# An encoder layer with a mixture of experts on eight cores: the routing table by matmul instead of by scattered stores, and another split of the weight loads

## The chip, the cores and the metric

The kernel runs on the 8 cores of one Trainium2 chip, each core on its own 2048 tokens of 16384, with no exchange between cores. A core has TensorE (matmul), VectorE, ScalarE, GpSimd and SyncE, and 16 DMA engines that move data between HBM and SBUF. The metric is the device time of the slowest core in microseconds (us).

## The reference, cut to what matters

One layer: windowed attention, a residual sum with a layer norm, a mixture of experts beside a shared expert, and a second residual sum with a layer norm. The change touches the second part and one load of the first.

```python
# x: 2048 tokens of a core x 1024; attention over a window of 17 keys per head, 16 heads of 64
x = layernorm(x + attention(x))
logits = x @ Wr + expert_bias                     # 8 experts
top_v, top_i = top_k(logits, 2); probs = softmax(top_v)
h = silu(x @ Wg[e]) * (x @ Wu[e])                 # 1024 -> 512, for each chosen expert e
out = sum over the two chosen e of probs * (h @ Wd[e])
out = out + (silu(x @ Sg) * (x @ Su)) @ Sd        # shared expert, 1024 -> 1024 -> 1024
x = layernorm(x + out)
```

## The kernel before, in words

Each engine has a program of its own (`prog_sync`, `prog_tensor`, `prog_vector`, `prog_scalar`, `prog_gpsimd`), written out in order by hand; semaphores join them. Nothing is reordered by a planner: an engine that waits holds everything behind it.

**Attention, 27 steps** (`for s in range(NS)`). In a step TensorE projects queries and keys for 20 steps, computes scores of tile s-4, and transposes and applies the attention of tile s-6. The band of 17 scores per row is cut out by a trip through HBM: SyncE stores the scores (`scdram<-sw`, L501), loads the band (`band<-scdram`, L525) and a table of key scales (`rkb<-ktdram`, `load_table`, L487), VectorE does the softmax (L1198 to L1225), SyncE scatters the probabilities into a zeroed wide form (`awdram<-prb`, L512) and loads that (`wide<-awdram`, L534) for TensorE's transposes (L776). At each fourth step `load_table` stands behind the load of `wide` (L538 to L540), since its table is only just written.

GpSimd, beside its arithmetic, copies weights in HBM from fp32 to bf16 (`precast`, L1920): gate and up weights of experts 4 to 7 into `wgbdram`, seven down weights into `wdbdram`, 15 copies of 1 MB (bf16), one a step from step 5 on. A DMA that casts is issued by GpSimd; plain ones by SyncE.

**The shared expert's first half** (`shared`, L835) fills TensorE's gaps from step 21 on: 32 pieces, each with eight matmuls on `SG` (L851) and eight on `SU` (L859), a SiLU on ScalarE (L1684) and a product on VectorE (L1281), stored to `hsdram` by SyncE (L482). 24 pieces (`NFILL`) lie in steps 21 to 26, eight behind them. `SG` and `SU` are cast-loaded by GpSimd at step 20 (L1965 to L1969), in the place where the query and key weights lay.

**Routing.** VectorE picks two experts per token (`pick`), TensorE counts ranks within each expert (`ranks`), VectorE turns them into addresses (`addresses`). GpSimd then scatters (token number, probability) pairs of 8 bytes into a table in HBM (`scatters`, L1937): 24 indirect stores of 128 pairs in step 24, eight after the attention (`NFILL + 1` on). It waits until all have landed, gathers the table by one indirect load (L2004), VectorE and two small matmuls transpose it (`blocks`, `table`, L957), and `toki` and `probs` give for each of 39 tiles of 128 rows the token and its weight.

**Experts.** For each tile GpSimd gathers 128 rows (`gather_rows`, L1989; three buffers, so gather t waits for TensorE's transposes of tile t-3, `rows_turn`), and TensorE does `rows_turn(t)`, then `gate_up(t-1)` (L991: 16 matmuls on weights in `wall` picked by a register), then `hidden_turn(t-2)`. `gate_up(t)` for t below 8 waits until expert t has landed. Expert 0 is cast-loaded by GpSimd in step 23, experts 1 to 3 after the attention (`load_expert`, L1931), experts 4 to 7 are copies loaded by SyncE (`load_copy`, L568), 6 and 7 after the last shared piece, whose weights lie in their place. Then come the down projections (`down`), stored to `ydram`, and the shared down projection with the gathers of both results (`shared_down`, `gather_y`).

The functions that the diff touches, with the profile's line numbers:

## Time and profile before

| | |
|---|---|
| time, median of 3 runs | 1210.0 us (1206.31 to 1250.41) |
| profiled execution | 1205.71 us, span 1204.2 us on the slowest core |
| spans of the 8 cores | 1179.6 to 1204.2 us |
| TensorE busy | 855.4 us (71% of the span) |
| VectorE, ScalarE, GpSimd busy | 448.2, 333.3, 324.8 us |
| moved by DMA | 190.39 MB, mean 158 GB/s |
| shares of the chain that ended last | PE 40%, DMA 23%, DVE 10%, issue 8%, POOL 8% |
| matmuls L851 and L859 (shared gate and up) | 256 each, 407 and 394 ns each |
| matmuls L987 (experts) | 624 and 264 and 48, 383 ns each in the gate and up stage |

In the views, PE is TensorE, PEld its weight load, DVE is VectorE, ACT is ScalarE, POOL is GpSimd, SP is SyncE, and SPq or POOLq the DMA issues of an engine. Times are us from the start of the span. A chain is followed back from the last instruction to what released it; "another core or an unknown queue" stands where the profile has no releaser. The granted clock is a share of TensorE's full 2.4 GHz.

### The profile page before, as it was taken

Reading aid. Unit: us, or ns where it says so; the run is one execution under the profiler, and the core shown is the slowest. Engines: PE = TensorE matmul, PEld = TensorE weight load, DVE = VectorE, ACT = ScalarE, POOL = GpSimd, SP = SyncE. Lnnn points to the kernel's source line nnn. Section 1 sums busy time; section 2 is a strip of 40 time slices with the busy share of each in tenths; the row PEclk is TensorE's granted clock in tenths of the full one; section 3 lists DMA queues with packets and bytes.
Section 4 is the critical chain, followed back from the end, with each engine's and each line's share of the span. In section 5 each row is a group of like instructions: output and inputs, shape, how many; then the busy total and the mean of one; then the engine's idle time right before and its main releaser. Section 6 shows DMA issues by size and latency. Waiting matters only on the chain.

```text
span 1204.2 us, 19167 instructions; the slowest of 8 cores (1179.6 to 1204.2 us)
## 1 busy us (share of the span) xinstructions
PE 855.4 (71%) x5755; PEld 450.2 (37%) x5755; DVE 448.2 (37%) x924; ACT 333.3 (28%) x601; POOL 324.8 (27%) x444
## 2 busy tenths in 40 slices
PE   2975877898887588638892981059999875976650
PEld 1542443554445355314440430025555432432220
DVE  2213555654655364435530350013323212423333
ACT  0231332445433233413210310002222222313223
POOL 3012122312322132323025030112222000038885
PEclk9987888988987778769996996569999997998785
DMA  9998887876986799696260489942222988887884
GB/s 168 164 168 136 139 145 128 181 156 140 157 172 110 129 151 148 157 172 139 70 135 1 92 216 116 184 111 63 63 70 65 263 212 299 315 280 215 282 266 144
DMA packets 122968, 190.39 MB, mean 158 GB/s; under 512 B 76211, under 2 KB 86067, under 8 KB 118536
## 3 DMA queue, kind: packets, MB, share of 16 engines
q1 hardware_dynamic: 103224, 117.77, 39.0%
q0 software_dynamic: 19648, 71.39, 33.5%
q8 instruction: 54, 0.88, 0.3%
q14 instruction: 42, 0.34, 0.2%
HBM read 168.02 MB, written 81.27 MB: 207 GB/s over the span
## 4 chain that ended last, share of the span: by engine, by line
PE 40%; DMA 23%; DVE 10%; issue 8%; POOL 8%; ACT 4%; SPq 3%; another core or an unknown queue 2%; DVEq 1%; ACTq 0%; POOLq 0%
PE ps L987 14%; PE ps L655 5%; DMA ydram<-yb 4%; DMA tabdram<-ent_sb,adr 4%; PE ps L666 4%; DMA awdram<-prb 3%; DMA xg<-xbdram,toki 3%; PE ps L678 3%; DVE bden L1218 3%; PE ps L859 3%; PE ps L851 3%; DMA rkb<-ktdram 2%; DMA scdram<-sw 2%; POOL XT L2039 2%
## 5 line engine op out<-in xcount | busy, mean ns | idle before, releaser
L987 PE MATMUL ps<-wall,xgT 128*128 x624 | 143.2, 383 | 0.2
L1073 PE MATMUL ps<-SD,hs 128*128 128x512 bf16 x256 | 71.2, 444 | 38.6 <-DVE xs L1537 20.9
L851 PE MATMUL ps<-XT,SG 128*128 128x512 bf16 x256 | 66.5, 407 | 29.4 <-DMA SU<-Su 17.9
L987 PEld LDWEIGHTS ps<-wall,xgT 128*128 128x128 bf16 x624 | 60.0, 99 | 66.7 <-issue 3.7
L655 PE MATMUL ps<-XT,WQ 128*128 128x448 bf16 (+1 forms) x320 | 73.1, 382 | 14.7 <-DMA WK<-Wk 14.7
L655 PE MATMUL ps<-XT,WK 128*128 128x464 bf16 (+1 forms) x320 | 82.3, 413 | 0.0
L666 PE MATMUL ps<-WV,XT 128*128 128x512 bf16 x304 | 79.3, 410 | 0.0
L987 PE MATMUL ps<-wall,XT 128*128 x264 | 63.1, 398 | 21.7 <-DVE yb L1522 19.2
L1755 ACT ACTIVATE sil<-ps 128x512 f32<-128x512 f32 x39 | 23.3, 597 | 198.3 <-PE ps L987 198.3
L859 PE MATMUL ps<-XT,SU 128*128 128x512 bf16 x256 | 63.8, 394 | 16.1 <-issue 10.7
L1992 POOL DMA_INDIRECT xg<-xbdram,toki x39 | 37.0, 948 | 138.6 <-PE ps L968 126.0
L1509 DVE TENSOR_TENSOR hb<-sil,ps 128x512 bf16<-128x512 f32 x39 | 26.8, 687 | 115.8 <-ACT sil L1755 115.8
L776 PE MATMUL ps<-sb_ident,wide 112*128 112x112 bf16 (+1 forms) x304 | 25.4, 238 | 57.2 <-DVE att L1174 53.8
L1281 DVE TENSOR_TENSOR hsb<-sil,ps 128x512 bf16<-128x512 f32 x32 | 22.0, 686 | 111.0 <-PE ps L859 67.9
L678 PE MATMUL ps<-WO,XT 128*128 128x512 bf16 x256 | 60.2, 379 | 0.0
L1073 PEld LDWEIGHTS ps<-SD,hs 128*128 128x128 bf16 x256 | 27.6, 111 | 82.0 <-issue 62.8
L1198 DVE TENSOR_TENSOR band<-band,rkb 112x272 f32<-112x272 f32 (+1 forms) x19 | 17.0, 895 | 107.6 <-DMA rkb<-ktdram 59.6
L1630 ACT ACTIVATE kr<-ps 128x464 bf16<-128x464 f32 (+1 forms) x40 | 21.0, 526 | 126.7 <-PE ps L655 126.6
L1684 ACT ACTIVATE sil<-ps 128x512 f32<-128x512 f32 x32 | 19.1, 598 | 130.3 <-PE ps L851 96.3
L1522 DVE TENSOR_SCALAR yb<-ps,probs 128x512 f32<-128x512 f32 x39 | 29.3, 750 | 67.6 <-DMA ydram<-yb 45.0
L1917 POOL TENSOR_SCALAR ust<-ust 128x1 f32<-128x1 f32 x16 | 4.4, 276 | 168.4 <-DVE ust L1252 168.3
L1630 ACT ACTIVATE vr<-ps 128x512 bf16<-128x512 f32 x38 | 22.7, 597 | 96.1 <-PE ps L666 96.1
(244 smaller groups left out, 1591.6 us busy)
## 6 DMA issues: line engine op xcount, KB each, us to landing
ydram<-yb SPq DMA_DIRECT2D x39, 512.0 KB, 3.8
scdram<-sw SPq DMA_DIRECT2D x36, 448.0 KB, 10.7
xr<-x SPq DMA_DIRECT2D x16, 512.0 KB, 8.1
x1dram<-xr SPq DMA_DIRECT2D x16, 512.0 KB, 6.8
wall<-wgbdram SPq DMA_DIRECT2D x4, 2048.0 KB
wide<-awdram SPq DMA_DIRECT2D x18, 448.0 KB, 5.6
wdbdram<-Wd POOLq DMA_DIRECT2D x7, 1024.0 KB, 14.0
wall<-wdbdram SPq DMA_DIRECT2D x7, 1024.0 KB
```

Of the source, the lines that this page charges most:

```text
L655: ins = pe.matmul(pP[use % 2][:, 0:w], W[:, 1024 * c + 128 * k:1024 * c + 128 * k + 128], xt(k, col, w), start=k == 0, stop=k == 7)
L666: ins = pe.matmul(pP[use % 2][:], xt(k, TQ * i, 128), WV[:, 1024 * k + 512 * gi:1024 * k + 512 * gi + 512], start=k == 0, stop=k == 7)
L678: ins = pe.matmul(pP[use % 2][:], xt(k, 128 * m, 128), WO[:, 1024 * k + 512 * gi:1024 * k + 512 * gi + 512], start=k == 0, stop=k == 7)
L851: ins = pe.matmul(g[:], SG[:, 1024 * f + 128 * c: 1024 * f + 128 * c + 128], xt(c, 512 * tb, 512), start=c == 0, stop=c == 7)
L859: ins = pe.matmul(u[:], SU[:, 1024 * f + 128 * c: 1024 * f + 128 * c + 128], xt(c, 512 * tb, 512), start=c == 0, stop=c == 7)
L987: ins = pe.matmul(out, lhsT, w.bitcast(BF16), start=first, stop=last)
L1073: ins = pe.matmul(b[z][:], hs[:, TOK * c + 128 * m: TOK * c + 128 * m + 128], SD[:, 1024 * c + 512 * z: 1024 * c + 512 * z + 512], start=c ...
L1218: chain(v.reciprocal(b3(bden, n), b3(bden, n)))
L1509: v.tensor_tensor(hb[t % 2][:], sil[t % 2][:], pairs[t % 2][1][:], ALU.mult).then_inc(v_h, 1)
L1522: v.tensor_scalar(yb[t % 3][:, 512:1024], pairs[(t + 2) % 3][1][:], probs[:, t:t + 1], None, ALU.mult).then_inc(v_y, 1)
L1630: a.activation(dst, src[:, 0:w], AF.Silu).then_inc(a_P, 1)
L1992: q.indirect_dma_start(out=xg[t % 3][:], out_offset=None, in_=xb_dram, in_offset=bass.IndirectOffsetOnAxis(ap=toki[:, t:t + 1], axis=0)).t ...
```

## The change

Five things are done together.

1. The table in HBM and all scatters are gone. VectorE writes for each of the 32 halves of token tiles a one-hot matrix of the place within a tile (`Rh`, in `places`) and, against the 39 tiles, an equality with products by tile number, by row number (ScalarE) and by three bf16 parts of the weight (`Vh`; VectorE and GpSimd). 32 matmuls of 195 columns at shared piece 30 sum them to the table, read by `table`.
2. `precast` copies the shared gate and up weights first (4 copies, `sgbdram`), then experts 1 to 3 (6) and the down weights (7): 17 copies, two of them added to steps 11 and 14.
3. SyncE loads `SG` and `SU` as two plain loads of 2 MB at the top of step 20, ahead of that step's score stores.
4. SyncE loads expert 1 once the last output projection is done and experts 2 and 3 after the attention; GpSimd cast-loads experts 4 to 7 between the gathers of rows, after gathers 2, 5, 8 and 11, and the first down weight after gather 14.
5. At each fourth step `load_table` is moved ahead of the load of `wide`.

The diff, cut to its core; sizes, semaphore names and host tables are left out:

```diff
             for s in range(NS):
                 i4, i5 = at_tile(s, 4), at_tile(s, 5)
+                if s == 20:
+                    sp.wait_ge(m_pre0, 64)
+                    sp.wait_ge(p_P, P_USE[("k", 39)] + 1)
+                    sp.dma_start(out=SG[:], in_=sgb_dram[0]).then_inc(m_sg, 16)
+                    sp.dma_start(out=SU[:], in_=sgb_dram[1]).then_inc(m_sg, 16)
                 if i4 is not None:
                     n = nq(i4)
                     for w in range(2):
...
                                  ).then_inc(m_g[i4 % 2], 16)
+                if i4 is not None and i4 % 4 == 0:
+                    sp.wait_ge(m_kt[(i4 // 4) % 2], 16 * (i4 // 8 + 1))
+                    load_table(i4)
                 if i5 is not None:
                     n = nq(i5)
                     sp.wait_ge(m_sca, 16 * (i5 + 1))
...
-                if i4 is not None and i4 % 4 == 0:
-                    sp.wait_ge(m_kt[(i4 // 4) % 2], 16 * (i4 // 8 + 1))
-                    load_table(i4)
...
                 sp.dma_start(out=wall[:, at:at + 8192],
-                             in_=wgb_dram[e - 4]).then_inc(m_e[e], 32)
-
+                             in_=wgb_dram[e - 1]).then_inc(m_e[e], 32)
+
+
+
+            sp.wait_ge(m_pre, 16 * 13)
+            sp.wait_ge(p_P, NP)
+            load_copy(1)
             attention_left(sp)
-            sp.dma_start(out=idf[0:ET, :], in_=idf_h).then_inc(m_rc, 16)
-
-            sp.wait_ge(m_pre, 16 * 15)
-            for e in (4, 5):
+            for e in (2, 3):
                 load_copy(e)
             for k in range(NFILL, 32):
                 store_hidden(k)
-            sp.wait_ge(p_shu, 32)
-            for e in (6, 7):
-                load_copy(e)
...
                         sp.dma_start(out=wall[:, at:at + 4096],
                                      in_=wdb_dram[d - 1]).then_inc(
-                                         m_wd if d < 4 else m_e[d], 16)
+                                         m_wd if d < 4 else m_wd4, 16)
...
-                if tb == 0 and f % 4 == 0:
-                    pe.wait_ge(m_sg[f // 4], 64)
+                if k == 0:
+                    pe.wait_ge(m_sg, 32)
...
             for k in range(NFILL, 32):
                 shared(k)
-                if k == NFILL + 1:
+                if k == NFILL:
                     ranks(1)
-
-            pe.wait_ge(v_route, 4)
-            pe.wait_ge(m_rc, 64)
-            pe.wait_ge(a_shs, 32)
-            pe.matmul(pST[:, 0:ET], tf39[0:ET, 0:128], idf[0:ET, :],
-                      start=True, stop=True)
-            pe.matmul(pST[:, ET:2 * ET], tf39[0:ET, 128:256], idf[0:ET, :],
-                      start=True, stop=True).then_inc(p_rank, 1)
-
+                if k == NFILL + TAB:
+
+
+                    pe.wait_ge(v_place, 2)
+                    pe.wait_ge(v_prod, 2)
+                    pe.wait_ge(a_prod, 1)
+                    pe.wait_ge(g_prod, 1)
+                    for j in range(32):
+                        ins = pe.matmul(pS[0][:, 0:5 * ET],
+                                        Rh[:, 128 * j:128 * j + 128],
+                                        view(Vh, ET * j, [[32 * ET, 5], [1, ET]]),
+                                        start=j == 0, stop=j == 31)
+                    ins.then_inc(p_rank, 1)
...
                 elif t == 1:
-                    pe.wait_ge(v_route, 1)
+                    pe.wait_ge(v_route, 3)
...
-            def probabilities(b):
-                m0, nm = (0, RB) if b == 0 else (RB, NTT - RB)
-                v.wait_ge(a_pr, b + 1)
-                v.tensor_scalar(view(entf, 4 * m0 + 1, [[4, nm], [1, 1]]),
-                                view(rs1, 64 + m0, [[1, nm], [1, 1]]), 0.5, 0.5,
-                                ALU.mult, ALU.add)
-                v.tensor_scalar(view(entf, 4 * m0 + 3, [[4, nm], [1, 1]]),
-                                view(rs1, 64 + m0, [[1, nm], [1, 1]]), -0.5, 0.5,
-                                ALU.mult, ALU.add).then_inc(v_ent, 1)
-
-            def addresses(b):
+            def places(b):
...
-                v.reduce_sum(rs1[:, 80:80 + nm], tmp, AX.X)
-                chain(v.reduce_sum(rs2[:, 0:nm], tmp2, AX.X))
-                v.tensor_copy(adr[:, m0:m0 + nm], rs1[:, 80:80 + nm])
-                v.tensor_copy(adr[:, 16 + m0:16 + m0 + nm],
-                              rs2[:, 0:nm]).then_inc(v_adr, 1)
+                v.reduce_sum(plc[:, m0:m0 + nm], tmp, AX.X)
+                chain(v.reduce_sum(plc[:, 16 + m0:16 + m0 + nm], tmp2, AX.X))
+                full = view(rt2b, 0, [[15 * nm, 2], [15, nm], [1, 15]])
+                p2, c2, r2 = (view(t, m0, [[16, 2], [1, nm]])
+                              for t in (plc, cc, rr))
+                chain(v.tensor_tensor(full, view(plc, m0, [[16, 2], [1, nm], [0, 15]]),
+                                      view(rc, 8, [[0, 2], [0, nm], [1, 15]]),
+                                      ALU.is_ge))
+                chain(v.reduce_sum(r2, full, AX.X))
+                chain(v.tensor_scalar(c2, r2, 128.0, None, ALU.mult))
+                chain(v.tensor_tensor(r2, p2, c2, ALU.subtract))
+                if b == 0:
+                    v.wait_ge(p_S, 4 * NAT)
+                for k in range(2):
+                    for m in range(m0, m0 + nm):
+                        j = 16 * k + m
+                        ins = v.tensor_scalar(Rh[:, 128 * j:128 * j + 128],
+                                              ub[:, 256:384], rr[:, j:j + 1], None,
+                                              ALU.is_equal)
+                ins.then_inc(v_place, 1)
...
-            def slot_numbers():
+            def vh(n, k=None):
+
+                return view(Vh, 32 * ET * n, [[16 * ET, 2], [ET, 16], [1, ET]])
+
+            def tile_rows():
...
-            def blocks():
-
-                v.wait_ge(m_blk, 16)
-                v.wait_ge(v_route, 2)
...
+                v.tensor_tensor(slots[:], cc[:], rr[:], ALU.add).then_inc(v_route, 1)
+                v.tensor_tensor(vh(5), view(cc, 0, [[16, 2], [1, 16], [0, ET]]),
+                                view(rc, 87, [[0, 2], [0, 16], [1, ET]]),
+                                ALU.is_equal).then_inc(v_prod, 1)
+
+            def products():
+
+                v.wait_ge(v_prod, 1)
+                v.tensor_tensor(vh(1), vh(5),
+                                view(rc, 87, [[0, 2], [1, 16], [0, ET]]), ALU.mult)
+                v.wait_ge(g_parts, 1)
+                v.tensor_tensor(vh(2), vh(5),
+                                view(wb, 0, [[16, 2], [1, 16], [0, ET]]), ALU.mult)
+                v.tensor_tensor(vh(3), vh(5),
+                                view(wb, 32, [[16, 2], [1, 16], [0, ET]]),
+                                ALU.mult).then_inc(v_prod, 1)
 
             def table():
                 v.wait_ge(p_rank, 3)
-                v.tensor_copy(toki[:], pST[:, 0:ET])
-                v.tensor_copy(probs[:], pST[:, ET:2 * ET]).then_inc(v_route, 1)
+                chain(v.tensor_copy(tcp[:], pS[0][:, 0:5 * ET]))
+                v.tensor_tensor(toki[:], tcp[:, 0:ET], tcp[:, ET:2 * ET],
+                                ALU.add).then_inc(v_route, 1)
+                chain(v.tensor_tensor(probs[:], tcp[:, 3 * ET:4 * ET],
+                                      tcp[:, 4 * ET:5 * ET], ALU.add))
+                v.tensor_tensor(probs[:], probs[:], tcp[:, 2 * ET:3 * ET],
+                                ALU.add).then_inc(v_route, 1)
...
                 if s == 24:
-                    probabilities(0)
-                    addresses(0)
+                    places(0)
...
             for k in range(NFILL, 32):
                 shared_hidden(k)
+                if k == NFILL:
+                    places(1)
                 if k == NFILL + 1:
-                    probabilities(1)
-                    addresses(1)
+                    tiles_of_experts()
+                    tile_rows()
                 if k == NFILL + 2:
-                    tiles_of_experts()
+                    products()
                 if k == NFILL + 3:
                     experts_of_tiles()
-                if k == NFILL + 4:
-                    slot_numbers()
-            blocks()
-            table()
+                if k == NFILL + TAB:
+                    table()
...
                 if k == NFILL:
                     first_weight(1)
+                if k == NFILL + 1:
+
+                    a.wait_ge(v_prod, 1)
+                    a.activation(Vh[:, 0:32 * ET], Vh[:, 160 * ET:192 * ET], AF.Copy,
+                                 scale=rc[:, 149:150]).then_inc(a_prod, 1)
...
             def precast(n):
 
-                if n < 8:
-                    e, z = 4 + n // 2, n % 2
-                    src, dst = (Wg_h, Wu_h)[z][e], bass.AP(
-                        wgb_dram.tensor, (n // 2) * 128 * 8192 + 4096 * z,
+
+                if n < 4:
+                    q.dma_start(out=bass.AP(sgb_dram.tensor,
+                                            (n // 2) * 128 * 8192 + 4096 * (n % 2),
+                                            [[8192, 128], [1, 4096]]),
+                                in_=(Sg_h, Su_h)[n // 2][:, 4096 * (n % 2):
+                                                         4096 * (n % 2) + 4096]
+                                ).then_inc(m_pre0, 16)
+                    return
+                n -= 4
+                if n < 6:
+                    e, z = n // 2, n % 2
+                    src, dst = (Wg_h, Wu_h)[z][e + 1], bass.AP(
+                        wgb_dram.tensor, e * 128 * 8192 + 4096 * z,
                         [[8192, 128], [1, 4096]])
                 else:
-                    src, dst = Wd_h[n - 7], wdb_dram[n - 8]
+                    src, dst = Wd_h[n - 5], wdb_dram[n - 6]
                 q.dma_start(out=dst, in_=src).then_inc(m_pre, 16)
...
-            def scatters(b):
-
-                q.wait_ge(v_ent, b + 1)
-                q.wait_ge(v_adr, b + 1)
-                for m in (range(RB) if b == 0 else range(RB, NTT)):
-                    for k in range(2):
-                        q.indirect_dma_start(
-                            out=tab_dram,
-                            out_offset=bass.IndirectOffsetOnAxis(
-                                ap=adr[:, 16 * k + m:16 * k + m + 1], axis=0),
-                            in_=ent[:, 4 * m + 2 * k:4 * m + 2 * k + 2],
-                            in_offset=None).then_inc(m_sct, 16)
+            def weight_parts():
+
...
+                gchain(q.tensor_copy(wb[:, 0:32], wts[:]))
+                gchain(q.tensor_tensor(wdf[:], wts[:], wb[:, 0:32], ALU.subtract))
+                gchain(q.tensor_copy(wb[:, 32:64], wdf[:]))
+                gchain(q.tensor_tensor(wdf[:], wdf[:], wb[:, 32:64], ALU.subtract))
+                q.tensor_copy(wb[:, 64:96], wdf[:]).then_inc(g_parts, 1)
+                q.wait_ge(v_prod, 1)
+                q.wait_ge(g_parts, 1)
+                q.tensor_tensor(view(Vh, 128 * ET, [[16 * ET, 2], [ET, 16], [1, ET]]),
+                                view(Vh, 160 * ET, [[16 * ET, 2], [ET, 16], [1, ET]]),
+                                view(wb, 64, [[16, 2], [1, 16], [0, ET]]),
+                                ALU.mult).then_inc(g_prod, 1)
...
                 if 5 <= s < 20:
                     precast(s - 5)
+                if s in (11, 14):
+                    precast(15 + (s - 11) // 3)
...
-                if s == 20:
-                    q.wait_ge(p_P, P_USE[("k", 39)] + 1)
-                    for j in range(4):
-                        load_w(SG, Sg_h, j, m_sg[j // 2])
-                        load_w(SU, Su_h, j, m_sg[j // 2])
                 if s == 23:
                     q.wait_ge(p_P, P_USE[("v", 2 * NAT - 1)] + 1)
                     load_expert(0)
-                if s == 24:
-                    q.wait_ge(m_tab0, 16)
-                    scatters(0)
...
             attention_left(q)
-            load_expert(1)
-            load_expert(2)
-            scatters(1)
-            q.wait_ge(m_sct, 16 * 32)
-            q.wait_ge(v_route, 1)
-            q.indirect_dma_start(
-                out=tb39[0:ET, :], out_offset=None,
-                in_=bass.AP(tab_dram.tensor, 0, [[256, 128], [1, 256]]),
-                in_offset=bass.IndirectOffsetOnAxis(ap=row39[0:ET, :], axis=0)
-            ).then_inc(m_blk, 16)
-            load_expert(3)
-            q.dma_start(out=wall[:, 0:4096], in_=Wd_h[0]).then_inc(m_wd0, 16)
-            q.wait_ge(v_route, 5)
-            q.wait_ge(m_zero, 64)
+            weight_parts()
+            q.wait_ge(v_route, 3)
             for t in range(ET):
                 gather_rows(t)
+
+                if t == 8:
+                    q.wait_ge(p_shu, 32)
+                if t in (2, 5, 8, 11):
+                    load_expert({2: 4, 5: 5, 8: 6, 11: 7}[t])
+                if t == 14:
+                    q.dma_start(out=wall[:, 0:4096], in_=Wd_h[0]).then_inc(m_wd0, 16)
```

## Rows read from the trace of the kernel before

**Rows 1.** busy time of each engine by stretch (from, to, length, then busy us)

```profile
629.00:660.00 31.00, 10.09 (x38) 3.62 (x36) 2.90 (x7) 2.29 (x5) 19.34 (x22) 0.71 0.04 1
...
703.00:798.00 95.00, 25.19 (x149) 12.15 (x146) 14.27 (x49) 3.58 (x6) 14.64 (x16) 0.67 1.00 167
```

**Rows 2.** the chain that ended last, in order: start, us, what

```profile
635.84 23.56 another core or an unknown queue
...
714.93 48.16 DMA tabdram<-ent_sb,adr
...
775.46 19.53 DMA xg<-xbdram,toki
798.17 5.82 PE ps L987 x16
...
833.30 3.45 PE ps L987 x16
```

**Rows 3.** landing of row gathers, first 760 to 800, then 800 to 930

```profile
DMA to landing us min/median/max: 3.5/18.2/18.8
...
DMA to landing us min/median/max: 3.2/3.3/4.3
```

**Rows 4.** timeline of POOL: start, us, engine, line, what, idle before

```profile
512.14 0.68 POOL L1816 DMA_DIRECT2D SG<-Sg  x1
...
623.12 1.08 POOL L1943 DMA_INDIRECT tabdram<-ent_sb,adr  x1 [24.90 <-DVE adr L1348]
...
651.69 0.96 POOL L1943 DMA_INDIRECT tabdram<-ent_sb,adr  x1 [0.27 <-issue]
...
766.12 0.58 POOL L2010 DMA_DIRECT2D wall<-Wd  x1
```

**Rows 5.** timeline of SP's queue, one softmax step

```profile
290.44 0.32 SPq L525 DMA_DIRECT2D band<-scdram  x1
...
293.24 0.37 SPq L487 DMA_DIRECT2D rkb<-ktdram  x1
```

**Rows 6.** DMA issues: KB each, median us to landing

```profile
wdbdram<-Wd POOLq DMA_DIRECT2D x7, 1024.0 KB, 14.0
...
hs<-hsdram SPq DMA_DIRECT2D x1, 4096.0 KB, 18.3
```

**Rows 7.** timeline of PE, first shared step

```profile
533.22 3.46 PE L851 MATMUL ps<-XT,SG 128*128 128x512 bf16 x8 [17.93 <-DMA SU<-Su]
```

**Rows 8.** timeline of SP's queue, steps 20 and 21

```profile
492.81 2.34 SPq L501 DMA_DIRECT2D scdram<-sw  x2
...
521.25 21.19 SPq L487 DMA_DIRECT2D rkb<-ktdram  x1
```

**Rows 9.** timeline of PE, both sides of the hole

```profile
634.95 1.89 PE L851 MATMUL ps<-XT,SG 128*128 128x512 bf16 x8 [1.32 <-ACT sil L1684]
...
660.28 3.57 PE L851 MATMUL ps<-XT,SG 128*128 128x512 bf16 x8 [9.18 <-ACT sil L1684]
```

**Rows 10.** timeline of PE, first and last of the last eight shared steps

```profile
695.32 1.90 PE L851 MATMUL ps<-XT,SG 128*128 128x512 bf16 x8
...
728.24 1.89 PE L859 MATMUL ps<-XT,SU 128*128 128x512 bf16 x8 [2.18 <-DVE hsb L1281]
```

**Rows 11.** timeline of DVE, a large and a small operation

```profile
688.63 1.23 DVE L1267 TENSOR_TENSOR xlo<-xr,xhi 128x1024 bf16<-128x1024 f32 x1 [1.47 <-POOL xhi L1866]
...
704.65 0.19 DVE L1345 TENSOR_REDUCE rs<-rt 128x4 f32<-128x32 f32 x1
```

**Rows 12.** DMA issues from 597 to 625, the first expert's halves

```profile
wall<-Wg POOLq DMA_DIRECT2D x1, 1024.0 KB, 12.3
...
wall<-Wu POOLq DMA_DIRECT2D x1, 1024.0 KB, 19.1
```

**Rows 13.** DMA queues from 622 to 660: packets, MB, share of 16 engines

```profile
q14 instruction: 2, 0.02, 1.8%
```

**Rows 14.** landing of all loads into wall

```profile
DMA to landing us min/median/max: 12.3/22.3/41.5
```

141 lines of the change are left out of this document (61 added, 80 removed).

## The prediction

> **What bounds the kernel now.** I read the busy time by stretch first, to find where TensorE is not at work. Its dense stretches cannot be changed by this edit; two holes can. In 629 to 660 us it is busy 10.1 of 31 us at a granted clock of 0.71, and in 703 to 798 us 25.2 of 95 us [rows 1]. The chain of waits then names what ends last in each hole: between 635.8 and 659.4 a releaser that the profile does not know, and from 714.9 the scatter of the routing table (48.2 us), its read-back and the first gather of token rows (19.5 us), until the first expert matmul at 798.2 [rows 2]. The gather itself is no slow operation: it lands in 3.3 us in the expert stage and in 18.2 us here [rows 3], because it stands in GpSimd's DMA queue behind the expert loads issued just before it, the last at 766.1 [rows 4]. From 798 on TensorE is full until the loads of the down weights; nothing there changes except which expert weights are still missing.
>
> The profiled execution took 1205.7 us (span 1204.2); the median shown is 1210.0, so 4.3 us go on top of a sum made in this trace.
>
> **The change, part by part.**
>
> *Table order in the softmax steps.* At every fourth step the load of `rkb` moves ahead of the wait for the probability scatter. In the step at 290 us SyncE issued `band` at 290.4 and `rkb` at 293.2 [rows 5]; the second now follows the first by 0.4 us, so 2.4 us are won. Three such steps give at most 7, none if the step is held elsewhere; I take 5.
>
> *Two more copies to bf16.* There are 17 instead of 15, two steps carry two. One lands 14.0 us after its issue [rows 6], beside score stores and band loads of the same step. All of both on the path would be 28 us, none 0; most of a copy runs beside TensorE work, so nearer to none: I take 6 lost.
>
> *Shared gate and up weights.* Now GpSimd issues eight cast loads from 512.1 [rows 4], TensorE waits 17.9 us for them until 533.2 [rows 7], and SyncE's issue of `rkb` is held 21.2 us at 521.3 [rows 8]. After the change SyncE issues two 2 MB loads ahead of its score stores at 492.8 [rows 8]. The nearest row is one plain 4 MB load on that queue, 18.3 us [rows 6], so both have landed near 512. Behind them in the same queue stand step 20's score stores, the probability store, `band`, `rkb` and `wide`. They land about 512, 513, 518, 518 and 519, so the softmax of tile 16 comes later than now; in return the 21 us hold one step on is gone. TensorE's next transposes need `wide` at 519; it resumes there instead of 533: 14 us won. If the loads take 10 us longer, it is 4; if the late scores hold the chain further, 10 are lost; if they land at once, 18 won.
>
> *The scatters.* 24 indirect stores occupy GpSimd from 623.1 to 652.7 [rows 4]. They go, with the eight later ones. In the hole TensorE ran one gate half at 635.0, and the next after the long wait at 660.3 [rows 9]. The first ends at 636.8; with its up half (1.7) the next would start at 638.6: 21.7 us. What follows runs at the lower clock, 3.6 us for eight matmuls where 1.9 is usual [rows 9, 10]: 3 more, 24.7 in all. Against it VectorE now writes 24 one-hot blocks there. No row has this form; between the 0.19 us of a small reduction and the 1.23 us of a 128x1024 operation [rows 11], nearest the small end for 128 columns of bf16, I take 0.19: 4.6 us. Net 20, with bounds of -5 (the hole stays) and 25.
>
> *The routing tail.* The last eight shared steps ran from 695.3 to 730.1, 34.8 us [rows 10], of which 27.6 are matmuls at 3.45 a step. VectorE's work between them grows: three one-hot products and an equality over 128x1248, each 1.2 times the 1.23 us operation [rows 11], so 6, eight one-hot blocks 1.5, less the address arithmetic that falls away. VectorE gates the next up half, and ScalarE's product waits for the equality with the next SiLU queued behind it, about 5 us; against that the waits on slow stores behind 10 MB of loads shrink. So I leave the 34.8, and add 3 for 32 table matmuls of 195 columns and 1 for the rest. GpSimd's product lies beside this. The table comes one step before the end, so token numbers are ready near 730.5, the first gather lands 4.3 later (issue 1.0, landing 3.3 [rows 3]), and after two transposes and a copy the first expert matmul starts near 737.5: 61 us before 798.2. Cover for the scatter is no longer needed; what is late next are the weights.
>
> *Experts 4 to 7.* Before, they were bf16 copies on SyncE, there in time: eight tiles take 35.1 us from 798.2 to 833.3 [rows 2]. Now they are casts on GpSimd, issued after gathers 2, 5, 8 and 11, and gather t waits for row transpose t-3. Tile t waits for expert t. The row for one expert is the first one: its halves land 12.3 and 19.1 us after issue beside other loads [rows 12], so I take 16 from issue for one alone, and 13.5 each in a run, twice the 6.8 between the halves. Expert 4 is issued at 735, due at tile 4, in time; but gather 3 stands behind it in the queue and is due at tile 2: 5 us. Expert 5 is issued about 744, behind it: tile 5 nearly waits. Expert 6 follows transpose 5, two tiles ahead of its use, and lands near 780 where tile 6 could start at 771.5: 8.5. Expert 7 follows transpose 8, which stands right before tile 7 itself: a bare load, 17. Three restarts at the lower clock cost up to 2.4 each (5.82 against 3.45 for 16 matmuls [rows 2]); I count 4.5. Together 35 lost, so tile 8 starts near 807.5, not 833.3.
>
> The Trainium skill, DMA: Bandwidth & Descriptors, section Anatomy of one DMA, fits a GpSimd DMA as 2.0 us plus its bytes at 436 GB/s; as an estimate, 4 MB of fp32 for one expert would be 11.6 us and the 35 only 19, which would give 1135. The trace's own first expert is slower than that, so I keep its row.
>
> **Sum:** 5 - 6 + 14 + 20 + 61 - 35 = 59 us. 1205.7 - 59 = 1147 for an execution like the one profiled, **1151** against the median.
>
> **Rivals.**
> - *The hole at 629 to 660 is not the scatters'.* For it: its releaser is unknown [rows 2], and the instruction queue moved two packets there that took 1.8% of 16 engines' 38 us, 11 us [rows 13]. If instructions simply come late at that place of the program, the hole stays: 25 less, 1176. Against it: GpSimd is held by the scatters until 652.7, when it alone can give the next row scale. The Trainium skill, Runtime: NRT & Kernel Launch, section Instruction fetch mechanics, says that instructions stream in 16 KiB blocks by the sequencer's own DMA queue, a cost mostly hidden; by that the hole would need something that delays the fetch, and the scatters are at hand.
> - *SyncE's queue becomes the wait.* 4 MB ahead of the score stores hold steps 20 and 21 by the full 18.3 us and more. For it: a single issue on that queue was already held for 21.2 us [rows 8]. Then 14 won become 10 lost: 1175.
> - *Slower than before: expert loads in front of the gathers.* Four experts, each load started only by the progress of the tiles that wait for it. At 16 us they cost 35; at the slowest landing of such a load, 41.5 [rows 14], expert 4 lands near 777, 5 and 6 each some 30 later, and 7 a full 41.5 behind transpose 8: about 115. That is 80 more, 1231. It passes 1210 from about 35 us an expert on. Against it: 41.5 was reached with three such loads, 4 MB of copies and eight scatters queued.
> - *The loads are nearly hidden.* If casts run at the first half's 12.3 us throughout [rows 12], the loss is under 15 and the shared tail loses its waits on stores (5): 1126.
> - *The change does not bring the table early.* If VectorE falls behind by two shared steps more, token numbers come after the last one: 7 more, 1158; inside the forecast's range.
>
> **How the numbers follow.** Forecast 0.55 (its own range 1128 to 1168, bounds of copies, one-hot work and loads), hole stays 0.11, SyncE's queue 0.11, loads slow 0.08, loads hidden 0.15. The range reaches down to 1115 and up to 1188, where a partly slow load or the hole and the queue together still lie. A measurement here tells 2% from no change: below 1186 is faster, above 1234 slower. Faster gets nearly all of the forecast, the hidden loads and most of the two middle rivals: 0.83; same 0.12; slower 0.05, the slow loads beyond their row.
>
> **What would show it.** Right: no gap in the shared steps of 8 us or more; first expert matmul some 60 us (plus what was won ahead of it) after its old place counted from the last shared steps; tile 7 waiting for `wall` right behind transpose 8, by 15 to 20 us; shared weights landing within 20 us of issue, TensorE's wait for them at most 5. Wrong: a hole of 20 us in the shared steps without scatters; a gather landing over 25 us; steps 20 and 21 longer than before; expert loads of over 30 us.

## The result, and the profile after

The changed kernel takes **1155.2 us** (median of 10 runs, 1149.2 to 1216.9) against 1207.9 (median of 10, 1200.7 to 1250.4): ratio **0.9575**, 95% interval 0.9538 to 0.9611. In the slowest execution of the changed kernel the cores of one die ran at a lower clock (0.75 to 0.76); ratios and mean spans here are of executions without that. Faster: the medians are 52.7 us apart, and 1155.2 lies 4 us above the forecast of 1151. The profiled execution took 1150.4 us (span 1148.8 on core 6; the cores 1135.1 to 1148.8), 55.3 less than the profiled one before (1205.7), where the sum said 59.

Busy time by stretch of the changed kernel; the columns are those of [rows 1]: from and to, length, busy us of PE, PEld, DVE, ACT and POOL, granted clock, DMA share, GB/s.

```profile
629.00:660.00 31.00, 30.92 (x183) 15.18 (x181) 10.74 (x19) 9.45 (x14) 2.90 (x5) 1.00 0.25 90
703.00:798.00 95.00, 57.87 (x326) 29.34 (x327) 15.22 (x24) 11.33 (x21) 18.36 (x23) 0.77 0.68 135
```

The stretch 629 to 660, 10.1 us busy before, is full, at clock 1.00. In the second stretch TensorE went from 25.2 to 57.9 busy us, but it isn't full (clock 0.77, DMA share 0.68): the rows below show waits for gathers and loads.

The chain that ended last, changed kernel (start, us, what); it answers to [rows 2]:

```profile
332.86 23.34 DMA scdram<-sw
...
495.33 19.11 DMA scdram<-sw
514.92 4.40 DMA rkb<-ktdram
...
700.20 5.41 DMA xg<-xbdram,toki
707.52 15.24 DMA xg<-xbdram,toki
...
736.66 16.10 DMA wall<-Wu
...
762.75 14.13 DMA wall<-Wu
...
784.51 3.45 PE ps L1002 x16
```

The scatter of 48.2 us and its read-back are gone. In their place stand the first gather (5.4 instead of 19.5), gather 3 behind expert 4's load (15.2), and the loads of experts 6 and 7 (16.1 and 14.1, the only entries of `wall<-Wu` in the chain). New too are score stores of 23.3 and 19.1 us, in steps 14 and 20.

SyncE's queue in step 20, and the landings of `SG` and `SU` by their tile view, changed kernel; it answers to [rows 8]:

```profile
492.62 0.43 SPq L504 DMA_DIRECT2D SG<-sgbdram  x1
...
493.68 1.96 SPq L513 DMA_DIRECT2D scdram<-sw  x2
...
514.50 0.32 SPq L537 DMA_DIRECT2D band<-scdram  x1
514.92 1.10 SPq L494 DMA_DIRECT2D rkb<-ktdram  x1
...
DMA to landing us min/median/max: 9.6/9.6/9.6
...
DMA to landing us min/median/max: 16.5/16.5/16.5
```

Two loads are issued at 492.6, land after 9.6 and 16.5 us, and the score stores behind them are done 19.1 us after 495.3 (chain). `band` and `rkb` follow at 514.5 and 514.9. The 21.2 us hold of `rkb` [rows 8] is gone.

TensorE, changed kernel (start, us, line, what; in brackets the idle time before and what ended it), with rows of ScalarE, VectorE and GpSimd behind:

```profile
522.22 0.91 PE L787 MATMUL ps<-sb_ident,wide 112*128 112x112 bf16 x8 [6.88 <-DMA wide<-awdram]
522.91 3.62 PE L862 MATMUL ps<-XT,SG 128*128 128x512 bf16 x8
...
661.86 1.90 PE L862 MATMUL ps<-XT,SG 128*128 128x512 bf16 x8
...
679.03 3.57 PE L862 MATMUL ps<-XT,SG 128*128 128x512 bf16 x8 [4.84 <-ACT sil L1700]
...
695.63 2.95 PE L972 MATMUL ps<-Vh,Rh 128*128 128x195 bf16 x32
...
708.88 4.72 PE L1002 MATMUL ps<-wall,xgT 128*128 x16 [0.17 <-issue]
...
723.83 5.79 PE L1002 MATMUL ps<-wall,xgT 128*128 x16
...
753.55 6.27 PE L1002 MATMUL ps<-wall,xgT 128*128 x16 [10.79 <-DMA wall<-Wu]
...
777.70 6.14 PE L1002 MATMUL ps<-wall,xgT 128*128 x16 [17.21 <-DMA wall<-Wu]
...
677.07 1.33 ACT L1767 ACTIVATE Vh<-Vh,rc_sb 128x1248 bf16<-128x1248 bf16 x1 [7.32 <-DVE Vh L1420]
...
670.07 1.39 DVE L1366 TENSOR_SCALAR Rh<-ub_sb,rr 128x128 bf16<-128x128 bf16 x8
...
675.52 1.45 DVE L1420 TENSOR_TENSOR Vh<-cc,rc_sb 128x1248 bf16<-128x1248 f32 x1
...
762.19 0.60 POOL L1964 DMA_DIRECT2D wall<-Wg  x1
```

To be seen: the first shared step at 522.9, where [rows 7] have 533.2 behind a wait of 17.9; a wait of 4.8 us for a SiLU that stands behind ScalarE's copy into `Vh`, which waited 7.3 for the equality; the first expert matmul at 708.9 instead of 798.2; and tiles 2, 6 and 7 late.

### The profile page after: what moved, and what is told of

Same layout as the page of the kernel before. It is cut to its first block, busy times and chain, and to the rows that moved or that the text cites. A ratio compares the mean times of both kernels' runs of the same rounds, so it can differ in the third digit from the quotient of the medians.

```text
span 1148.8 us, 19222 instructions; the slowest of 8 cores (1135.1 to 1148.8 us)
## 1 busy us (share of the span) xinstructions
PE 855.6 (74%) x5783; PEld 450.6 (39%) x5783; DVE 462.4 (40%) x952; ACT 334.6 (29%) x602; POOL 293.7 (26%) x415
## 4 chain that ended last, share of the span: by engine, by line
PE 39%; DMA 27%; DVE 11%; POOL 8%; issue 8%; ACT 3%; SPq 2%; DVEq 1%; ACTq 0%; POOLq 0%
PE ps L1002 13%; DMA scdram<-sw 9%; DMA ydram<-yb 5%; PE ps L666 4%; DMA rkb<-ktdram 4%; PE ps L870 4%; PE ps L862 4%; PE ps L677 3%; DMA xg<-xbdram,toki 3%; PE ps L689 3%; DMA wall<-Wu 3%; POOL XT L2065 2%; DVE bden L1233 2%; DMA WK<-Wk 2%; SPq L513 2%
## 5 line engine op out<-in xcount | busy, mean ns | idle before, releaser
L1002 PE MATMUL ps<-wall,xgT 128*128 x624 | 149.5, 395 | 28.5 <-DMA wall<-Wu 28.0
L1088 PE MATMUL ps<-SD,hs 128*128 128x512 bf16 x256 | 70.6, 441 | 40.2 <-DVE xs L1553 20.4
L666 PE MATMUL ps<-XT,WQ 128*128 128x448 bf16 (+1 forms) x320 | 70.6, 372 | 17.3 <-DMA WK<-Wk 17.3
L677 PE MATMUL ps<-WV,XT 128*128 128x512 bf16 x304 | 76.9, 400 | 0.0
L1002 PE MATMUL ps<-wall,XT 128*128 x264 | 62.1, 395 | 19.1 <-DVE yb L1538 17.7
L1776 ACT ACTIVATE sil<-ps 128x512 f32<-128x512 f32 x39 | 23.3, 597 | 172.5 <-PE ps L1002 172.5
L1538 DVE TENSOR_SCALAR yb<-ps,probs 128x512 f32<-128x512 f32 x39 | 29.3, 751 | 64.1 <-DMA ydram<-yb 43.2
L787 PEld LDWEIGHTS ps<-sb_ident,wide 112*128 112x128 bf16 (+1 forms) x304 | 20.3, 111 | 80.4 <-issue 78.5
L1646 ACT ACTIVATE vr<-ps 128x512 bf16<-128x512 f32 x38 | 22.7, 597 | 93.6 <-PE ps L677 93.6
L666 PEld LDWEIGHTS ps<-XT,WK 128*128 128x128 bf16 x320 | 35.5, 116 | 32.4 <-issue 15.4
## 6 DMA issues: line engine op xcount, KB each, us to landing
scdram<-sw SPq DMA_DIRECT2D x36, 448.0 KB, 11.6
wdbdram<-Wd POOLq DMA_DIRECT2D x7, 1024.0 KB, 15.7
```

The costliest lines, as they stand in the source:

```text
L666: ins = pe.matmul(pP[use % 2][:, 0:w], W[:, 1024 * c + 128 * k:1024 * c + 128 * k + 128], xt(k, col, w), start=k == 0, stop=k == 7)
L677: ins = pe.matmul(pP[use % 2][:], xt(k, TQ * i, 128), WV[:, 1024 * k + 512 * gi:1024 * k + 512 * gi + 512], start=k == 0, stop=k == 7)
L787: ins = pe.transpose(pTb[:, TQ * t:TQ * t + n], wide[i % 2][0:n, 128 * p:128 * p + 128], ident[0:n, 0:n])
L1002: ins = pe.matmul(out, lhsT, w.bitcast(BF16), start=first, stop=last)
L1088: ins = pe.matmul(b[z][:], hs[:, TOK * c + 128 * m: TOK * c + 128 * m + 128], SD[:, 1024 * c + 512 * z: 1024 * c + 512 * z + 512], start=c ...
L1538: v.tensor_scalar(yb[t % 3][:, 512:1024], pairs[(t + 2) % 3][1][:], probs[:, t:t + 1], None, ALU.mult).then_inc(v_y, 1)
```

## The experiments

Eleven kernels ran, in four groups, each beside the kernel before. Differences of a few us are read from the mean of the eight cores' spans over the compared runs (the runs of one kernel lie within 3 to 9 us of each other), the time from the slowest core. Two tables hold what the paragraphs use. First, the softmax of tile i: start of its reciprocal (`bden`), us, mean of the eight cores in the profiled execution, worked out from VectorE's timeline. Tile i is scored in step i + 4; a step's length in the table is the difference to the tile before.

| kernel | tile 15 | tile 18 | step of tile 4 | 7 | 10 | 13 | 16 | 17 |
|---|---|---|---|---|---|---|---|---|
| before | 489.8 | 582.1 | 27.0 | 29.3 | 25.7 | 23.7 | 22.3 | 40.1 |
| changed | 492.9 | 576.5 | 24.9 | 31.9 | 33.1 | 24.4 | 29.5 | 24.1 |
| e0 changed | 489.8 | 574.2 | 24.5 | 32.4 | 32.0 | 24.2 | 29.9 | 24.1 |
| e1 | 479.5 | 569.4 | 24.3 | 29.7 | 26.6 | 23.9 | 21.6 | 38.6 |
| e2 | 491.3 | 582.9 | 25.2 | 31.7 | 31.6 | 24.3 | 21.5 | 39.8 |
| e3 | 493.9 | 581.2 | 26.9 | 30.1 | 30.8 | 24.1 | 31.5 | 25.7 |
| e10 | 502.1 | 587.0 | 33.3 | 29.7 | 26.4 | 30.6 | 31.0 | 24.1 |

Second, the expert stage from TensorE's timeline (means of the eight cores, us), and the mean span.

| kernel | first expert matmul | tile 8 | tiles 0 to 7 | first down matmul | mean span (before, same chip) |
|---|---|---|---|---|---|
| before | 787.3 | 821.8 | 34.5 | 956.6 | |
| changed | 704.1 | 776.7 | 72.6 | 907.7 | |
| e0 changed | 701.3 | 774.3 | 73.0 | 905.6 | 1140.7 (1188.7) |
| e4 | 782.8 | 817.2 | 34.4 | 951.8 | 1180.8 (1189.2) |
| e5 | 700.8 | 767.6 | 66.8 | 899.7 | 1134.3 (1189.2) |
| e6 | 705.1 | 756.6 | 51.5 | 889.5 | 1120.7 (1189.2) |
| e7 | 695.5 | 765.7 | 70.3 | 898.1 | 1131.5 (1189.2) |
| e8 | 696.2 | 746.9 | 50.8 | 879.9 | 1115.0 (1188.1) |
| e9 | 694.8 | 743.2 | 48.4 | 873.8 | 1105.9 (1188.1) |

**e0, the changed kernel again.** 

> The changed kernel itself, beside the three that undo one part of it, so that their differences are read on one chip. Both theories: 1155 us, ratio to the kernel before 0.957, within 0.004.

Measured: 1152.5 us, ratio 0.9587 (0.9555 to 0.9620).

**e1, the shared weights by casts again, no copies of them.**

```diff
-                    sp.dma_start(out=SG[:], in_=sgb_dram[0]).then_inc(m_sg, 16)
-                    sp.dma_start(out=SU[:], in_=sgb_dram[1]).then_inc(m_sg, 16)
...
-                if 5 <= s < 20:
-                    precast(s - 5)
-                if s in (11, 14):
-                    precast(15 + (s - 11) // 3)
+                if 7 <= s < 20:
+                    precast(s - 3)
...
+                if s == 20:
+                    for j in range(4):
+                        load_w(SG, Sg_h, j, m_sg[j // 2])
+                        load_w(SU, Su_h, j, m_sg[j // 2])
```

> The changed kernel with the shared gate and up weights loaded as before: eight cast loads by GpSimd at step 20, no copies of them, so 13 copies and at most one in a step. My sum has +14 for SyncE's route and -6 for the two extra copies, so this should be 8 us slower than the changed kernel, near 1163, with TensorE waiting about 18 us for SU after step 20 and SyncE's rkb held some 20 us. Rival: the copies eat the whole gain, no difference (1155, within 3). Rival: the route is a loss, 3 us or more faster.

Measured: 1148.7 us, ratio 0.9551 (0.9511 to 0.9591); mean span 1136.1, 4.6 under e0. The slower time that I expected didn't come; the last of the three named, 3 us or more faster, is nearest. The two intervals overlap, so this part of the change is worth nothing here, or costs a little. The waits are back, 16.3 us of SyncE and 12.5 of TensorE (some 20 and 18 expected):

e1, SyncE's queue and TensorE's first shared step:

```profile
523.71 16.32 SPq L494 DMA_DIRECT2D rkb<-ktdram  x1
...
532.06 3.57 PE L857 MATMUL ps<-XT,SG 128*128 128x512 bf16 x8 [12.51 <-DMA SU<-Su]
```

**e2, casts, all 17 copies kept.** e1's edit without the block on `precast`. 

> As e1, but all 17 copies stay (those of SG and SU are then read by nobody): only the route of the load is undone. My sum: 14 us slower than the changed kernel, 1169; the trace of the changed kernel, whose softmax of tile 17 comes 9.7 us earlier counted from that of tile 15, says 10, 1165. Rival (the late score stores give it back): no difference. e2 less e1 is the price of the copies: 6 by my sum, 0 if they are hidden, up to 28 if both lie on the path.

Measured: 1158.8 us, ratio 0.9638 (0.9603 to 0.9672); mean span 1149.6. Against e0 the route by SyncE wins 8.8 us (7.2 of it between tiles 15 and 18 of the table: 91.6 against 84.4), and against e1 the copies cost 13.4 (11.8 at tile 15). The table says where most of it lies: 7.0 of the 11.8 in the steps of tiles 7 and 10, whose scores are stored beside the doubled copies of steps 11 and 14; the rest is spread over other steps by up to 1.6 each. The slower of the two score stores of these steps takes 19.5 and 20.6 us in e2, 10.4 and 12.1 in e1 (means of the cores). The chain at tile 10, of e2 first and then of e1, from the softmax of tile 9 (341.6) to that of tile 10 (368.0):

```profile
333.61 23.64 DMA scdram<-sw
357.33 4.70 DMA band<-scdram
```

```profile
341.64 1.86 DVE bden L1228
...
361.79 1.73 PE ps L684 x8
367.97 1.86 DVE bden L1228
```

In e1 no store stands in the chain between these two; in e2, as in the changed kernel, the score store does, with 23.6 us. My expectation for e1 used the 6 us of two more copies than before (17 against 15), but e1 and e2 differ by four (17 against 13): that is the miss.

**e3, the table's load in its old place.**

```diff
-                if i4 is not None and i4 % 4 == 0:
-                    sp.wait_ge(m_kt[(i4 // 4) % 2], 16 * (i4 // 8 + 1))
-                    load_table(i4)
                 if i5 is not None:
...
+                if i4 is not None and i4 % 4 == 0:
+                    sp.wait_ge(m_kt[(i4 // 4) % 2], 16 * (i4 // 8 + 1))
+                    load_table(i4)
                 mt = turn_of(s)
```

> The changed kernel with the load of rkb of every fourth step back behind the load of wide. My sum: 5 us slower, 1160 (bounds 0 to 7). Rival: those steps are held by the score store, no difference (1155, within 2). Against both: in step 20 rkb now ends the wait (514.9, 4.4 us in the chain), and there the old place could cost 10 us or more.

Measured: 1155.9 us, ratio 0.9604 (0.9573 to 0.9635); mean span 1146.1, 5.4 more than e0, as the sum had it. The ratios alone don't tell it from e0; the four steps of this kind, of tiles 4, 8, 12 and 16, grow by 2.4, 1.7, 2.3 and 1.6 (mean of the cores; the sum had three of them at 2.4), and that of tile 7 shrinks by 2.3.

**e4, the kernel before with 24 scatters moved behind the attention.**

```diff
-                if s == 24:
-                    q.wait_ge(m_tab0, 16)
-                    scatters(0)
...
             load_expert(2)
+            q.wait_ge(m_tab0, 16)
+            scatters(0)
             scatters(1)
```

> The kernel before, with the 24 scatters of step 24 moved behind the attention, right ahead of the other eight; the same 32 scatters then follow the loads of experts 1 and 2. If GpSimd's scatters make the hole (my step), TensorE's 21.7 us wait in the shared steps near 635 is gone (no gap over 5 us there) and the softmax of the last tile is followed by the last eight shared steps some 22 to 25 us earlier; the 24 late issues of 1.2 us cost up to 29 in the tail, less where the slow landing of the last scatter (48 us) covers them: 1185 to 1215 in all. Rival (instructions come late at that place of the program): the hole of about 20 us stays and the time is 1210 to 1239.

Measured: 1195.1 us, ratio 0.9923 (0.9880 to 0.9966). Stretch and chain of e4:

```profile
629.00:660.00 31.00, 30.84 (x170) 14.88 (x172) 10.52 (x22) 10.07 (x16) 3.67 (x6) 1.00 0.15 54
```

```profile
711.51 56.09 another core or an unknown queue
...
775.58 17.32 DMA xg<-xbdram,toki
796.46 5.30 PE ps L987 x15
```

With the scatters elsewhere TensorE is busy 30.8 of the 31 us at clock 1.00 (29.5 or more on every core), so the scatters made the hole, and the rival of instructions that come late at that place of the program falls. From the softmax of the last tile (585.0) to the first of the last eight shared steps (667.0) are 82.0 us, 25.2 less than before (81.5 against 103.8 in the mean of the cores).

That is within 2% of the kernel before, as the late issues are not covered, though I had thought that possible. From the first of the last eight shared steps to the first expert matmul e4 takes 118.7 us, before 101.5 (means), so 17 of the 22 us won are lost again. On the slowest core, 4, the last scatter is issued at 710.6 and lands 56 us later, behind four loads of two experts in its queue. On cores 0 to 3 the read-back follows after 20 to 33 us, but the hole comes again beside the 32 scatters, which run from 662.7 to 703 on core 0 (TensorE, core 0 of e4):

```profile
680.85 3.57 PE L851 MATMUL ps<-XT,SG 128*128 128x512 bf16 x8 [10.31 <-ACT sil L1684]
691.58 3.57 PE L859 MATMUL ps<-XT,SU 128*128 128x512 bf16 x8 [7.16 <-issue]
708.88 3.57 PE L851 MATMUL ps<-XT,SG 128*128 128x512 bf16 x8 [13.72 <-ACT sil L1684]
```

How the scatters hold the other engines is open. The prediction named GpSimd's row scale, which comes only behind them. On cores 4 and 5 of the kernel before it is what TensorE's wait (14.8 and 15.7 us) leads back to. On core 1, which the prediction read, it is not (TensorE, ScalarE and GpSimd of the kernel before; "remote" is a releaser that the profile doesn't show):

```profile
647.53 3.57 PE L859 MATMUL ps<-XT,SU 128*128 128x512 bf16 x8 [10.70 <-issue]
659.54 0.60 ACT L1684 ACTIVATE sil<-ps 128x512 f32<-128x512 f32 x1 [23.70 <-remote]
653.09 0.57 POOL L1918 TENSOR_TENSOR ust<-ust,sb_gb 128x1 f32<-128x1 f32 x1
```

The row scale is there at 653.7. TensorE begins the up half after 10.7 us for which the profile shows no wait, and ScalarE's SiLU starts at 659.5, 22.7 us after the end of the gate matmuls that feed it (634.95 and 1.89 [rows 9]).

**e5, expert 4 right after the attention.**

```diff
             attention_left(q)
+            load_expert(4)
             weight_parts()
...
-                if t in (2, 5, 8, 11):
-                    load_expert({2: 4, 5: 5, 8: 6, 11: 7}[t])
+                if t in (5, 8, 11):
+                    load_expert({5: 5, 8: 6, 11: 7}[t])
```

> The changed kernel with expert 4's two loads issued right after the attention instead of after gather 2, the other three as they are (after gathers 5, 8 and 11). My step says that gather 3 waited 5 us behind expert 4 and that 6 and 7 are waited for because their issue hangs on the tiles: so tile 2's wait of 5 us goes, those for experts 6 and 7 (11 and 17) stay: 5 faster, 1150. Rival (bandwidth, not the order): experts 1 to 3 land later by what expert 4 takes and the first gather behind it lands late: no gain or up to 10 slower.

Measured: 1144.4 us, ratio 0.9494 (0.9395 to 0.9593); mean span 6.4 under e0. TensorE's tiles 0 to 8 in e5:

```profile
709.42 5.30 PE L1002 MATMUL ps<-wall,xgT 128*128 x16 [0.57 <-issue]
...
715.00 3.62 PE L1002 MATMUL ps<-wall,xgT 128*128 x16
...
719.13 3.62 PE L1002 MATMUL ps<-wall,xgT 128*128 x16
...
747.27 5.32 PE L1002 MATMUL ps<-wall,xgT 128*128 x16 [7.10 <-DMA wall<-Wu]
...
769.80 6.00 PE L1002 MATMUL ps<-wall,xgT 128*128 x16 [16.54 <-DMA wall<-Wu]
...
776.30 3.62 PE L1002 MATMUL ps<-wall,xgT 128*128 x16
```

Tile 2 follows tile 1 at once, the waits for experts 6 and 7 stay (7.1 and 16.5). The first expert matmul is not late either (700.8, e0 701.3): for tile 2 the order was the cause, not the rate.

**e6, all four loads as early as their places allow.** The edit of e5, and:

```diff
-                if t == 8:
-                    q.wait_ge(p_shu, 32)
-                if t in (5, 8, 11):
-                    load_expert({5: 5, 8: 6, 11: 7}[t])
+                if t == 2:
+                    load_expert(5)
+                if t == 3:
+                    q.wait_ge(p_shu, 32)
+                if 3 <= t < 7:
+                    load_half(6 + (t - 3) // 2, (t - 3) % 2)
```

> The changed kernel with expert 4 loaded right after the attention, expert 5 behind gather 2, and the halves of 6 and 7 behind gathers 3 to 6, none waiting for a later tile. My step: 42 us of transfers for 5, 6 and 7 from 704 on end near 746, and tile 7 would be due at 738: of 40 us lost in the first eight tiles 12 to 18 stay, 22 to 28 faster, 1130. Rival (the loads are at their rate, not at their order): the eight tiles stay within 8 us of the 75.6 us that they take, 1150.

Measured: 1140.3 us (1126.9 to 1185.4), ratio 0.9397 (0.9260 to 0.9534); mean span 20.0 under e0. Tiles 0 to 7 take 51.5 instead of 72.6, 21.1 less: 17 lost instead of 38, just under the 22 to 28 expected. No wait for a load of weights is left; 11.7 us (mean of the cores) are waits for row gathers, which now stand between and behind these loads in GpSimd's queue.

**e7, the table two shared steps sooner.** `TAB` from 6 to 4, ScalarE's copy from the second to the third of the last eight steps, and a wait of `table` for `etab`. 

> The changed kernel with the 32 table matmuls two shared steps earlier (behind the fifth of the last eight) and ScalarE's product one shared step later, where it doesn't wait for the equality. ScalarE's wait of 7.3 us and TensorE's of 4.8 behind it go, the first gather (5.4 us) comes to lie beside the last shared steps: first expert matmul 8 to 9 us earlier; expert 5 to 7 follow the gathers, so of that 5 to 9 stay at the end: 1147. Rival (VectorE is the bound of these steps): table matmuls wait for the products and nothing is won, 1155.

Measured: 1142.1 us, ratio 0.9486 (0.9382 to 0.9590); mean span 9.2 under e0. TensorE of e7:

```profile
674.95 1.89 PE L870 MATMUL ps<-XT,SU 128*128 128x512 bf16 x8 [1.90 <-DVE hsb L1296]
...
681.48 1.89 PE L870 MATMUL ps<-XT,SU 128*128 128x512 bf16 x8 [2.92 <-DVE hsb L1296]
683.20 2.95 PE L972 MATMUL ps<-Vh,Rh 128*128 128x195 bf16 x32
...
699.43 3.40 PE L1002 MATMUL ps<-wall,xgT 128*128 x15 [0.70 <-issue]
```

The 4.8 us wait became two for VectorE of 1.9 and 2.9, together as long, so the rival came in part. The table matmuls stand two steps earlier (683.2; 695.6 in the changed kernel). The first expert matmul comes 5.8 us earlier than in e0 (695.5 against 701.3, means), but only 4.0 of that are the edit's: counted from the first of the last eight shared steps it comes after 41.0 us instead of 45.0. That is half of the 8 to 9 expected; 1.9 of the 5.8 lie ahead of the edit, and tiles 0 to 7 add 2.7.

**e8, e6 and e7 together.** 

> The changed kernel with e6's order of the expert loads and e7's table two shared steps sooner. The two should add up and more: with token numbers some 13 us earlier, expert 5's load starts beside the last shared steps, and only 6 and 7 (28 us from 702 on, due near 724 and 728) are late: of 40 us lost in the first eight tiles 5 to 10 stay. e6's 20 and e7's 9 together, and up to 8 more: 1113 to 1123. Rival (the loads' rate is the bound, both gains are the same microseconds): e6's time, 1130 to 1137.

Measured: 1125.8 us, ratio 0.9378 (0.9349 to 0.9408); mean span 25.7 under e0, between both expectations. Tiles 0 to 7 took 50.8, no better than in e6: 16 us stay lost where I expected 5 to 10. Gathers 4 and 7 now wait in GpSimd's queue behind the halves of experts 6 and 7, in the chain of e8:

```profile
704.05 19.80 DMA xg<-xbdram,toki
725.45 18.74 DMA xg<-xbdram,toki
745.28 3.61 PE ps L1002 x16
```

Expert 5's load is issued at 695.1, and gather 7, behind the last half, has landed at 744.2: 49 us for three experts, 16.4 each with the gathers between them, not the 14 I reckoned with.

**e9, e8 with e1's edit.** 

> e8 with the shared weights loaded as in e1 (casts by GpSimd at step 20, no copies of them). e1 was 4 us faster than the changed kernel; if that lies ahead of the shared steps and is independent of the tail, e9 is 4 us faster than e8. Rival (the shared steps start later by the cast loads and the tail catches that up in e1 only): no difference.

Measured: **1117.0 us**, ratio **0.9299** (0.9276 to 0.9322), the best here, 8.8 under e8, twice the 4 expected. In the profiled executions, whose mean spans are 6.1 us apart (1107.3 and 1113.4), e9 is 8.0 earlier at tile 15, of which the wait for `SU` takes most back (1.7 at tile 18), 1.4 earlier at the first expert matmul, 3.7 at tile 8 and 6.1 at the first down matmul (873.8 against 879.9). From there both take 233.5 us. So the gain lies in the expert stage, behind the part that the edit touches: TensorE waits 10.3 us for row gathers there instead of 14.3 (means). Why they come sooner is not shown.

**e10, the doubled copies in steps 8 and 17.** `if s in (8, 17)` for `(11, 14)`. 

> The changed kernel with its two doubled copies in steps 8 and 17 instead of 11 and 14. Averaged over the eight cores the softmax of tile 10 follows that of tile 9 by 33 us in the changed kernel and by 26.6 without the copies of SG and SU; tile 7 follows 6 by 32 and 29.7. If two copies in one step hold that step's score store wherever they stand, these two steps fall back by about 5 and 2 us, two others grow by as much, and the time stays: 1152, within 4. Rival (step 14 is a bad place of its own, its store meets something else): the gap stays at tile 10, no change either, but no other step grows. Rival (other steps have room): 5 to 7 us faster.

Measured: 1166.5 us, ratio 0.9675 (0.9613 to 0.9737). The steps of tiles 7 and 10 fall back to 29.7 and 26.4, those of tiles 4 and 13 grow from 24.5 and 24.2 to 33.3 and 30.6. The slower score store goes along: 19.0 and 19.9 us for tiles 4 and 13 (11.6 and 12.2 in e0), 9.8 and 12.5 for tiles 7 and 10 (20.4 and 21.4; means of the cores). So in these four steps a second copy holds the step it stands in, by 2 us (step 11) to 9 (step 8), and 11 and 14 were the cheaper places: the four together grow by 6.9 us. Against the kernel before on its own chip (mean span 1195.1, slower than elsewhere) e10 wins 41.9 us where e0 wins 48.0, 6 less. My 1152, from moves that cancel, was wrong.

## Why the prediction was right, and where its steps missed

The forecast case is the one that came, with 52.7 of the 59 us between the medians and 55.4 between the two profiled spans. That the total came so near is in part luck: terms missed by up to 6.6 us, to both sides, and made up for each other; and the median before was 1207.9 here, from which the same 59 us would have given 1149. Each term of the sum, read as [rows N] against the answering rows above (core 1 before, core 6 after):

| term | predicted | measured | how read |
|---|---|---|---|
| order of `rkb` | +5 | +5.4 | e3 less e0, mean span |
| two more copies | -6 | -5.6 | tile 15, mean of the two executions (491.4) less before (489.8), plus the 4.1 that e3 gives the order there |
| `SG` and `SU` by SyncE | +14 | +9.7 | tile 15 to tile 17: 64.5 before, 54.8 after |
| hole of the scatters | +20 | +24.3 | softmax of the last tile to the first of the last eight shared steps: 107.2, then 83.0 |
| routing tail | +61 | +55.8 | that shared step to the first expert matmul: 102.9, then 47.0 |
| experts 4 to 7 | -35 | -40.5 | first expert matmul to tile 8: 35.1, then 75.6 |
| tile 8 to the end | 0 | +6.6 | 370.9, then 364.3 |

Up to tile 15 the two cores are 0.5 us apart (493.6 and 494.1) where the first two terms leave 1; -0.5 + 9.7 + 24.3 + 55.8 - 40.5 + 6.6 = 55.4, the whole difference of the two spans (1204.2 and 1148.8). In the means of the eight cores the last five terms are 8.8, 21.5, 56.2, -38.1 and 4.8. The second term is the least certain: tile 15 alone lies 3.1 us apart in the two executions of the changed kernel. The softmax starts used here are those of the reciprocal of tiles 15, 17 and 18: 493.6, 558.1 and 588.1 before, 494.1, 548.9 and 578.9 after.

**SyncE's route (14, measured 9.7; with its copies, 8.8 less 13.4).** As a package this missed most (a loss of 4.6 by e1, where the sum has a gain of 8). The landings were as predicted (16.5 us against some 18.3), and what stood behind the loads came up to 3.4 us later than said: the score stores landed at 514.4 (512 predicted), the probability store at 516.4 (513), `band` at 518.1 and `rkb` at 519.3 (518 each), `wide` at 521.9 (519), and TensorE's transposes stood at 522.2. One sign of being wrong came by half: step 20 grew (tile 16, 22.3 to 29.5 us), but step 21 shrank by more (tile 17, 40.1 to 24.1). The price of the copies was right against 15 copies; that the route needs four of them, which the old route doesn't, I didn't set against it. e1 shows that this part alone is no gain.

**The tail (61, measured 55.8).** I left the eight shared steps at their 34.8 us, setting ScalarE's wait of "about 5" against stores. The wait came as 4.8 us (the row at 679.0), with 3.6 for the next eight matmuls at the lower clock (granted 0.50 there), and it wasn't given back: token numbers were ready 37.3 us after the first of these steps, where 35.2 stood. The gather landed 5.4 us after its issue, not 3.3. VectorE's new work was sized well: eight one-hot blocks 1.39 us (1.5), the equality 1.45 (1.5). e7 wins 4 us of this back.

**The hole (20, measured 24.3; 21.5 in the mean)** goes with the scatters, and comes again beside them on four of the eight cores, by e4. The size was right, as it was read off the idle time. The ground given, GpSimd's row scale behind the scatters, is not what ended the wait on the core that was read (e4, above); what did stays open. By the Trainium skill, Runtime: NRT & Kernel Launch, section Instruction fetch mechanics, the cost of fetching the next block of instructions is mostly hidden. The packets agree on core 0 of the kernel before, where TensorE stood 19.7 us without a shown wait while the two packets of the instruction queue took 0.2% of 16 engines' 44 us, 1.4 us in all; on core 1 two took 11 us [rows 13]. That the scatters delay instructions in another way is not excluded. The 24 one-hot blocks were charged with 4.6 us, and by the row of eight (1.39) they take 4.2; how much of that TensorE waited for is not shown.

**The expert loads (-35, measured -40.5)** went wrong in the way that was described: tile 2 late by 5.8 (5), tile 6 by 10.8 (8.5), tile 7 by 17.2 (17); the rest of the 40.5, 6.7, are mostly restarts at the lower clock (4.5): the rows of tiles 2, 6 and 7 have 5.8, 6.3 and 6.1 us for 16 matmuls where 3.6 is usual (granted clock 0.62, 0.57 and 0.58 in them). The two loads of expert 7, issued at 762.2, had landed at 776.9: 14.7 us with little beside them. The Trainium skill, DMA: Bandwidth & Descriptors, section Anatomy of one DMA, gave 11.6 as an estimate; the trace is 3 us above that and 1 below the 16 I took. e5 and e6 show that the order of issue, not the rate, made 21 of the 38 us lost in the mean of the cores.

Of the rivals, none came: no hole stayed, SyncE's queue gave back 4 of 14 and not 24, and the loads of experts that TensorE waited for took 14 to 16 us, not 41.5. The 6.6 us after tile 8 were in no term: some 4 of them lie in the last gate tiles (first down matmul 48.9 earlier, tile 8 45.1, means of the cores); where the rest lies is not shown.

## What to carry to other kernels

Here a tail that ended in a serial trip through HBM was worth more (55.8 us) than the busy time that replaced it, but the loads that it covered came due at once (40.5 lost): list each of them with its place in the queue, and issue it as soon as its memory is free, not when its user is near (e6: 20 us). In the four steps tried, a second copy was paid for by the score store of its step, so a copy made to shorten a later load has to be charged with all the copies that it needs (e1, e2). And an engine's idle time that goes when something else is moved shows who made it, not how (e4).

## What the runs showed of the hardware that was not expected

- Two cast copies of 1 MB in one step nearly double that step's 448 KB score stores: the slower of two takes 19.0 to 21.9 us in such steps (changed kernel, e0, e2, e10) and 9.2 to 12.6 in the same steps with one copy, in the means of the cores. When the copies move, the slow stores move along (e10).
- Small stores behind large loads in one queue landed late, and not alike on all cores: of e4's 32 scatters behind four loads the last landed 56 us after its issue on core 4, and on cores 0 to 3 the read-back that waits for it followed after 20 to 33.
- While GpSimd issues scatters, other engines can stand still without a wait that the profile explains: 10.7 us of TensorE and 23.7 of ScalarE on core 1 before, and again on cores 0 to 3 of e4, but not on its cores 4 to 7.
